# The low parts of the attended rows: subtraction on VectorE, interleaved with the score work, or on GpSimd

## What was changed

The three subtractions that make the low parts leave GpSimd's instructions and enter VectorE's. VectorE makes part g in the slot after the one in which ScalarE makes high part g, that is in slots 14, 15 and 16, behind that slot's maxima and behind the side job of the slot before. The operation, its operands, its semaphores and the waits of the other engines on them are the same. Two of the four units do it (those that finish a layer-0 unit), six operations on a core.

```diff
@@ gpsimd
-            def att_lo_part(unit, g):
-                pool.wait_ge(att_hi_out.sem, att_hi_out.at(unit, g + 1))
-                pool.tensor_tensor(attT_lo[:, g, :], oT[:, g, :], attT_hi[:, g, :].bitcast(F32),
-                                   ALU.subtract).then_inc(att_lo_out.sem, 1)
-
@@ gpsimd, unit()
                     if switching:
                         split_weight(6)
-                    for g in range(G):
-                        att_lo_part(post, g)
                     if switching:
                         split_weight(7)
@@ vector
+            def att_lo_part(unit, g):
+                dve.wait_ge(att_hi_out.sem, att_hi_out.at(unit, g + 1))
+                dve.tensor_tensor(attT_lo[:, g, :], oT[:, g, :], attT_hi[:, g, :].bitcast(F32),
+                                  ALU.subtract).then_inc(att_lo_out.sem, 1)
+
@@ vector, unit()
                     if slot:
                         for todo in jobs_done(slot - 1, own, post, nxt):
                             job(*todo)
+                    if post is not None and post.layer == 0 and slot - 1 in SPLIT_ATTENDED:
+                        att_lo_part(post, SPLIT_ATTENDED.index(slot - 1))
                     if nxt is not None and nxt.layer and slot in BIAS_SLOTS:
                         finish_bias(nxt, BIAS_SLOTS.index(slot))
```

## What the kernel has to compute

```python
def reference(x, adj, ...):                       # x (16, 512, 384), adj (16, 512, 512)
    x = _layernorm(x + _L0_gnn_ref(x, adj, adj, ...))
    x = _layernorm(x + _L1_gnn_ref(x, adj, ...))

def _L0_gnn_ref(x, spatial_encoding, edge_encoding, Wq, Wk, Wv, bv, Wo, bo):
    q, k, v = x @ Wq.T, x @ Wk.T, x @ Wv.T + bv   # 12 heads of 32
    scores = einsum('bqhd,bkhd->bhqk', q, k) * 384 ** -0.5 + (spatial_encoding + edge_encoding)
    p = nan_to_num(softmax(where(any(scores != 0), scores, -inf)))
    return einsum('bhqk,bkhd->bqhd', p, v) @ Wo.T + bo

def _L1_gnn_ref(x, adj, Wq, bq, Wk, bk, Wv, bv, beta):
    q, k, v = x @ Wq + bq, x @ Wk + bk, x @ Wv + bv
    scores = einsum('bqhd,bkhd->bhqk', q, k) / sqrt(32) + beta * adj
    return einsum('bhqk,bkhd->bqhd', softmax(where(adj > 0, scores, -9e15)), v)
```

## Baseline

| what | value |
|---|---|
| time, median of 3 runs (lowest to highest) | 300.22 us (299.68 to 301.04) |
| the profiled execution: time / span of its slowest core | 300.12 us / 298.3 us |
| spans of the 8 cores | 295.6 to 298.3 us |
| granted TensorE clock of the cores, mean share of full speed | 0.958 to 0.971 |
| TensorE matmuls busy | 275.0 us, 92% |
| VectorE busy | 225.2 us, 76% |
| ScalarE busy | 227.1 us, 76% |
| GpSimd busy | 113.0 us, 38% |

### One profiled run, no edit

How to read it: one execution, slowest core, us unless ns; L and a number is a source line. 1 busy time by engine, 2 the same in 40 slices (tenths; PEclk the granted TensorE clock), 3 DMA queues, 4 the chain that set the end, 5 groups by cost and what they waited for, 6 DMA issues and landing times.

```text
span 298.1 us, 6451 instructions; the slowest of 8 cores (295.6 to 298.3 us)
## 1 busy us (share of the span) xinstructions
PE 275.0 (92%) x2180; PEld 185.0 (62%) x2180; DVE 225.2 (76%) x590; ACT 227.1 (76%) x556; POOL 113.0 (38%) x105
## 2 busy tenths in 40 slices
PE   7789989899999979999999998999999999987980
PEld 7548755567575648677657565857757646454660
DVE  2186578655969677987479887798887799989893
ACT  4357789787899784697678989369888999987732
POOL 1384597211238653628537505120404501121112
PEclk9978999999999988999999997899999999999997
DMA  7991079886077383238226719103825608456202
GB/s 137 281 246 59 1 187 230 179 184 167 3 164 194 78 196 98 81 89 195 72 70 159 195 39 210 36 2 85 198 76 128 154 2 184 102 136 163 93 0 107
DMA packets 18688, 37.12 MB, mean 125 GB/s; under 512 B 4320, under 2 KB 10208, under 8 KB 18656
## 3 DMA queue, kind: packets, MB, share of 16 engines
q1 hardware_dynamic: 18656, 36.72, 50.4%
HBM read 12.06 MB, written 1.57 MB: 46 GB/s over the span
## 4 chain that ended last, share of the span: by engine, by line
PE 66%; DVE 8%; SPq 7%; DMA 6%; issue 6%; ACT 4%; POOL 2%; ACTq 0%; DVEq 0%; POOLq 0%
PE ps_work L721 27%; PE ps_s L830 14%; PE ps_work L838 12%; SPq L490 7%; PE ps_work L869 6%; PE ps_work L857 5%; DVE minus_s L1072 4%; DMA moved_probs<-swapped 3%; DMA oT<-in_L_gnn_Wk_dram 3%; DVE swapped L1091 2%; POOL xT_lo L591 2%; PE ps_work L886 1%; ACT minus_s L972 1%; ACT xT_hi L964 1%; PE ps_work L751 1%
## 5 line engine op out<-in xcount | busy, mean ns | idle before, releaser
L1072 DVE CUSTOM_DVE_ANT_0 minus_s<-ps_s,bias 128x512 f32<-128x512 f32 x192 | 123.0, 683 | 46.8 <-PE ps_s L830 36.7
L972 ACT ACTIVATE minus_s<-minus_s,minus_max 128x512 f32<-128x512 f32 x192 | 137.3, 717 | 24.3 <-DVE minus_max L1072 19.7
L838 PEld LDWEIGHTS ps_work<-ident,minus_s 128*128 128x128 f32 x416 | 48.1, 143 | 30.3 <-issue 16.1
L830 PE MATMUL ps_s<-k_sb,q_sb 32*128 32x512 f32 x384 | 64.0, 645 | 2.8 <-ACT q_sb L958 1.0
L838 PE MATMUL ps_work<-ident,minus_s 128*128 128x128 f32 x416 | 63.4, 282 | 2.6 <-ACT minus_s L972 0.8
L986 ACT ACTIVATE turned_probs<-ps_work 128x512 f32<-128x512 f32 x90 | 52.8, 586 | 14.0 <-PE ps_work L838 14.0
L1091 DVE STREAM_TRANSPOSE swapped<-minus_s 128x512 f32<-128x512 f32 x88 | 57.2, 686 | 1.3 <-ACT minus_s L972 1.3
L972 ACT ACTIVATION_READ_ACCUMULATOR minus_s<-minus_s,minus_max 128x1 f32 x192 | 36.8, 192 | 0.0
L830 PEld LDWEIGHTS ps_s<-k_sb,q_sb 32*128 32x128 f32 x384 | 19.7, 183 | 17.2 <-issue 9.5
L587 POOL TENSOR_SCALAR bias<-raw 128x512 f32<-128x512 f32 x8 | 15.5, 1933 | 27.7 <-DMA raw<-in_adj_dram 16.9
L869 PE MATMUL ps_work<-moved_probs,v_sb 128*32 128x256 f32 x352 | 21.3, 382 | 2.3 <-DMA moved_probs<-swapped 2.1
(11 more groups left out here) (100 smaller groups left out, 343.9 us busy)
## 6 DMA issues: line engine op xcount, KB each, us to landing
moved_probs<-swapped SPq DMA_DIRECT2D x176, 128.0 KB, 2.4
raw<-in_adj_dram SPq DMA_DIRECT2D x7, 512.0 KB, 4.1
x_rows<-in_x_dram SPq DMA_DIRECT2D x2, 768.0 KB, 9.0
out_dram<-x_rows SPq DMA_DIRECT2D x8, 192.0 KB, 2.1
turned_probs<-in_x_turned_dram SPq DMA_DIRECT2D x3, 256.0 KB, 4.5
scratch<-in_x_turned_dram SPq DMA_DIRECT2D x1, 768.0 KB, 7.4
turned_probs<-in_L_gnn_Wv_dram SPq DMA_DIRECT2D x1, 576.0 KB, 10.6
x_rows<-in_L_gnn_Wo_dram SPq DMA_DIRECT2D x1, 576.0 KB, 7.7
```

The source lines that it names most:

```text
L830: pe.matmul(ps_s[:, t % GH, :], q_sb[rows, g, P * c:P * c + P], k_sb[rows, g, :], start=True, stop=True, tile_position=(HD * h, 0)).then_i ...
L838: mm = pe.transpose(to[:, P * kc:P * kc + P], probs[:, t // GH % HELD, t % GH, P * kc:P * kc + P], ident[:])
L972: act.activation(probs[:, t // GH % HELD, t % GH, :], minus_s[:, t // GH % HELD, t % GH, :], ACT.Exp, bias=minus_max[at], scale=-1.0, accu ...
L1072: dve.tensor_tensor_reduce(minus_s[:, t // GH % HELD, t % GH, :], ps_s[:, t % GH, :], bias[:, 2 * half + c, :], -1.0, BIG, ALU.add, ALU.mi ...
```

## A guess before measuring

TensorE was taken to carry most of the chain, restarting when the third low part ends. Delays of 1.0 + 0.9 = 1.9 us, perhaps a little more from the lower clock, gave 302.2 us, range 300.5 to 304.0 us.

## On the chip

New time over old: 1.0101, so slower.

The changed kernel took 303.5 us (median), beside 300.4 us for the kernel before on the same chip: 1.0101 times as long, 95% interval 1.0069 to 1.0134, so 3.0 us slower (2.1 to 4.0 us). It is slower by 1%, clear of its interval, and the forecast of 302.2 us lay 1.3 us short of it. The medians are taken over the runs in which no die's cores ran longer at a lower clock than the other's; one of the six of the changed kernel, at 332.2 us, is left out. The profiled execution has a span of 301.5 us where the kernel before had 298.3 us.

The account below looks back on a forecast made before the run.

Parts of the forecast that it names:

- The end of the third low part sets TensorE's restart: At both hand-overs, TensorE's first product with Wo starts 0.14 to 0.15 us behind GpSimd's last subtraction.
- The price of 0.60 us for a step of VectorE: VectorE's next operation follows each step 0.60 us later; third low part ready at 110.3 us, first hand-over.
- the sum of the delays, 1.0 + 0.9 us: Third low part late by 1.0 us at the first hand-over and 0.9 us at the second, together 1.9 us.
- VectorE's added work costs nothing more: Behind the hand-over VectorE waits for the products anyway, so its 3.6 us of added work costs nothing more.
- GpSimd's freed time buys nothing: GpSimd loses three subtractions of 1.27 us but gains nothing, as its next work there waits for transfers.
- The way to the other side: Later TensorE waits on VectorE and ScalarE in the same units swallow the delay: 300.5 us; no change given 0.33.
- A longer idle of TensorE may add a little at the lower clock: At the hand-overs, TensorE's longer idle may add a little at the lower clock; no size given.

## Afterwards

### Why the prediction was right, and what it made too small

**Main cause.** The change put the third subtraction behind two transposes and the row maxima of a slot in VectorE's order, and TensorE waits for its end. There are two hand-overs on a core, where TensorE goes over to the product with Wo; I count from the start of TensorE's eight score instructions ahead of the "r" work (slot 12). GpSimd had finished the third subtraction 8.14 us behind that start at the first hand-over, VectorE finished it at 9.25 us, although the operation itself takes 0.69 us there instead of 1.27 us. TensorE's product with Wo started 0.15 us behind it in both kernels, so it restarted 1.11 us late there and 0.99 us late at the second hand-over, on every core. That it is the place and not the engine or the load is shown: with all three subtractions on VectorE, but the third ahead of those transposes and maxima, the restarts came at 7.66 and 7.24 us (8.29 and 7.81 us before the change) and the kernel took 299.27 us, 0.9969 times the kernel before.

**"The end of the third low part sets TensorE's restart"**: right on all eight cores, before and after the change.

**The price of 0.60 us for a step of VectorE (two subtractions, the maxima of slot 16, the third subtraction), and the sum of the delays, 1.0 + 0.9 us**: right to 0.1 us at each hand-over. The trace has the subtraction at 0.69 us and the next operation 0.60 us behind its start. I forecast the low part for 110.3 us; it was ready at 109.57 + 0.69 = 110.26 us in a run whose hand-over began 0.1 us earlier. The missing 0.1 us at each hand-over is the difference between the step, after which VectorE goes on, and the end of the operation, for which the waiting engine has to wait.

**"VectorE's added work costs nothing more"**: right. Behind the hand-over its idle time before the first addition of the product to the residual shrank from 2.64 to 2.18 us, and from 2.39 to 1.57 us at the second; it is still idle. The kernel that took 299.27 us has all six subtractions on VectorE, too. With three more on VectorE at each hand-over, and GpSimd's left in place, the kernel took 1.2 us longer, and its restarts were 1.3 us late in sum, since the two engines slow each other; for the load by itself nothing is left, to within about 0.6 us.

**"GpSimd's freed time buys nothing"**: right. Its next large work still waits for a transfer; in the changed kernel it started at 115.19 us:

```profile
115.19 2.11 POOL L558 TENSOR_TENSOR w_hi<-raw,one_col 128x1152 fp32r<-128x1152 f32 x1 [12.15 <-DMA raw<-in_L_gnn_Wq_dram]
```

The prediction did not ask what else stands behind this transfer. GpSimd makes the factors of the layer norm after it, and TensorE comes to need them. This costs nothing in the changed kernel, but it takes back a part of what a shorter hand-over gains: in the kernel with the third subtraction ahead of the transposes TensorE waited 1.57 us for them on one core, and of 2.2 us in the hand-overs (medians of the cores) the time showed 1.0 us.

**The way to the other side, that later waits of TensorE swallow the delay**: did not come about. Between the two hand-overs TensorE has 59.2 us of work in 60.0 us in both kernels.

**"A longer idle of TensorE may add a little at the lower clock"**: the step that was mis-sized. The delays sum to 2.1 us and the kernel lost 3.0 us; the rest is about 0.9 us by difference (0 to 1.9 us by the interval of the loss), and I put it down to the clock. On the slowest cores of the two profiled executions it can be added up: the restarts are 2.1 us late, the stretches behind them are 1.15 and 0.07 us longer, and the spans differ by 3.2 us. Before the change the clock fell at the first hand-over too, and stayed low until about 113.1 us. After it, five of eight cores had a mean granted clock of 0.86 instead of 0.93 between 97 and 122 us, on core 4 with the 1.2 GHz level until about 116.4 us, so that the stretch from the restart to the next score wave took up to 6.93 us against 5.77 us. The metric is the slowest core, so the unlucky cores count. That filling the idle keeps the clock is shown for the first hand-over: with 8 filling products in the changed kernel and 4 in the kernel before, the clock stayed at the upper level on all cores of both, that stretch took 4.23 us in both, and the kernels differed there by 1.11 us, the delay alone. The idle at the restart is not all of it: with the third subtraction ahead of the transposes it was 0.24 us, and six of eight cores still fell, behind a stretch in which TensorE's last two scores waited 0.69 us for VectorE's maxima. At the second hand-over the clock added nothing that the profiles show: the stretch behind the restart was 5.90 us after and 6.04 us before, and the mean granted clock from 172 to 197 us was 0.86 on seven of eight cores before and on all eight after. A later fall of the clock, between 265 and 275 us, came on four cores after the change and on two before; no run here shows whether the change has a part in that. The Trainium skill, "TensorE: Matmul & The Clock Gate", section "Part 1: The HAM clock gate (the "warmup" mystery)", has the array's clock set by a monitor of how busy TensorE has lately been, with half rate after idling, and warns that the count of slow products changes from run to run. The rows agree on the half rate, and on the variation, with 0.93 or 0.86 on cores that run the same program.

### What to carry to other kernels

When work moves to a faster engine whose queue is strictly in order, price it from the moment when that engine gets to it: here 0.69 us instead of 1.27 us came 1.1 us later, and moving the same instruction ahead of two transposes and the maxima turned the loss of 3 us into a gain of 1 us. Then look at what the waiting engine's clock does in the idle: a delay on TensorE near a fall of its clock cost itself and about half again here, and it did so on some cores only, of which the slowest sets the time. A few products that fill an unavoidable idle can be worth more than they cost (4 at each hand-over of the kernel before: 1.0% of its time), as long as they end inside it: 14 in the changed kernel ran past it and gained nothing. And look for the next chain that the sooner engine will meet. Here a transfer and GpSimd's order behind it took back a part of the gain on some cores.

### What the runs showed of the hardware

VectorE and GpSimd hold each other up when both subtract tiles that lie in SBUF. With three subtractions of VectorE added beside GpSimd's, 1.27 us became 1.50 us on GpSimd, and 0.69 us became 0.92 us on VectorE (means of six), up to 1.53 us. Beside VectorE's maxima, which read one operand from PSUM, GpSimd's subtraction kept its 1.27 us in the kernel before. The Trainium skill, "SBUF — State Buffer", section "Who interferes with whom", says that a VectorE instruction with two SBUF inputs contends with a GpSimd instruction that reads SBUF; this run agrees.

A product of a 128x128 identity in f32 by another took 0.22 us at the upper clock, two recorded products each (16 records for 8), and about twice that at the lower clock: 8 of them took 3.6 us on the core that was at the lower clock for longest.
